# Unit 0 of a DLRM tower: six tables by unsplit fp32 matmuls, two gathers fewer

## The diff under test

In unit 0, tables 0 to 4 and the added table are multiplied as the raw fp32 data, by one fp32 matmul a chunk instead of two fp32r ones; tables 5 to 9 stay split. The added table is not gathered in unit 0 any more (one gather fewer in each half unit), and its load and its ids stand ahead of the weights' loads. The low halves of tables 0 to 4 are made behind unit 0's one-hot pieces, since they overwrite the raw data. ScalarE's high halves come in the order 5, 6, 0, 1, 2, 3, 7, 8, 9, 4.

```diff
@@ -80,10 +80,11 @@
     GRING = 2
     HOTS = 4
     OFTEN = EXTRA_UNITS
+    WHOLE = 5
 
     assert UNIT == 2 and N1 == 4 and N2 == 2 and NH % PER_ROW == 0
     assert ZC * ZR == PAIRS and HR == 128 and PC * PIECES == HC and GB * M <= BANK and FR <= FP
-    assert min(OFTEN, default=2) >= 1
+    assert 0 in OFTEN and len(OFTEN) > 1
 
     def is_last(j):
         return j == UNITS - 1
@@ -135,12 +136,16 @@
             after[end] += l1[1:2] + following[1:2] + rows[NB + 1:NB + 2] + l1[2:] + rows[NB + 2:NB + 3]
         else:
             after[end] += following[:2] + rows[NB:NB + 2 if last else NB + 3]
-        found = []
+        found = [("split", o) for o in SPLITS[:2]] if i == 0 else []
         for o in tables:
             found += [("held", o)]
+            if i == 0 and o + 2 < len(SPLITS):
+                found += [("split", SPLITS[o + 2])]
             if o + 2 <= end:
                 found += hot_steps(o + 2)
             found += after[o]
+        if i == 0:
+            found += [("low", o) for o in range(WHOLE)]
         rest = following[2:]
         if whole:
             return found + gram[:HALF] + [("parts", 0)] + rows[-1:] + rest + l2 + gram[HALF:] + l3
@@ -149,6 +154,8 @@
         found += gram[:HALF - 1] + rows[-1:] + rest + gram[HALF - 1:HALF]
         return found + [("weights low", 0), ("parts", 0)] + gram[HALF:]
 
+    SPLITS = [WHOLE, WHOLE + 1, *range(WHOLE - 1), *range(WHOLE + 2, NH), WHOLE - 1]
+    high_nth = {o: n for n, o in enumerate(SPLITS)}
     plan = [steps(i) for i in range(UNITS)]
 
 
@@ -431,12 +438,12 @@
                 load_table(sp, o)
                 if o == AHEAD:
                     sp.dma_start(idx[:, UNIT:, :], ids_g[:, UNIT:, :]).then_inc(other_ids_in, 16)
+            sp.dma_start(often_raw[:], often.rearrange("p (c d) -> p c d", c=EC)).then_inc(often_in, 16)
+            load_ids_rows(0, NH // PER_ROW)
             load_dense(0)
             for i in range(UNITS):
                 if i == 0:
                     weights()
-                    if OFTEN:
-                        sp.dma_start(often_raw[:], often.rearrange("p (c d) -> p c d", c=EC)).then_inc(often_in, 16)
                 if not is_last(i):
                     for p in range(NH // PER_ROW):
                         load_ids_rows(i + 1, p)
@@ -498,14 +505,19 @@
             def table(i, o):
                 if o % 2 == 0:
                     bank_free(i, ("held", o // 2))
+                raw = i == 0 and (o < WHOLE or o == EXTRA)
+                if raw:
+                    pe.wait_ge(often_in if o == EXTRA else held_in[o], 16)
+                elif i == 0:
+                    pe.wait_ge(held_split, o - WHOLE + 1)
+                elif i == 1 and o < WHOLE:
+                    pe.wait_ge(held_split, NH - WHOLE + o + 1)
+                elif o == EXTRA and i == OFTEN[1]:
+                    pe.wait_ge(often_split, 1)
                 if o == EXTRA:
-                    if i == min(OFTEN):
-                        pe.wait_ge(often_split, 1)
-                    high, low = often_h, often_l
+                    high, low, whole = often_h, often_l, often_raw
                 else:
-                    if i == 0:
-                        pe.wait_ge(held_split, o + 1)
-                    high, low = held_h[:, o, :, :], held_l[:, o, :, :]
+                    high, low, whole = (part[:, o, :, :] for part in (held_h, held_l, held_raw))
                 dst = ps_feat[:, slot_of(i, ("held", o // 2)), (o % 2) * UC:(o % 2 + 1) * UC]
                 pieces = pieces_of(o)
                 for q, (first, count) in enumerate(pieces):
@@ -514,6 +526,10 @@
                     for c in range(count):
                         moving = hot[:, n % HOTS, c, :]
                         ends = q == len(pieces) - 1 and c == count - 1
+                        if raw:
+                            ins = nc.tensor.matmul(dst, whole[:, first + c, :], moving.bitcast(fp32),
+                                                   start=q == 0 and c == 0, stop=ends)
+                            continue
                         nc.tensor.matmul(dst, high[:, first + c, :], moving, start=q == 0 and c == 0, stop=False)
                         ins = nc.tensor.matmul(dst, low[:, first + c, :], moving, start=False, stop=ends)
                     ins.then_inc(hot_used, 1)
@@ -521,7 +537,7 @@
             def products(i, b):
                 if b % HALF == 0:
                     if i == 0:
-                        pe.wait_ge(held_split, NH)
+                        pe.wait_ge(held_split, NH - WHOLE)
                     h = b // HALF
                     pe.wait_ge(act_out, max(n for (u, kind, k), n in copy_nth.items()
                                             if u == i and (kind != "rows" or k // NB <= h)) + 1)
@@ -647,8 +663,8 @@
         def _(act):
             def table_raw(o):
 
-                if o - 2 >= DIRECT:
-                    act.wait_ge(held_split, o - 1)
+                if o - 2 >= WHOLE:
+                    act.wait_ge(held_split, o - 1 - WHOLE)
                 act.wait_ge(held_in[o], 16)
                 nc.scalar.copy(ps_raw[o % 2], held_raw[:, o, :, :].rearrange("p c d -> p (c d)")).then_inc(raw_copied, 1)
 
@@ -727,19 +743,16 @@
                         dense_part(i)
                     elif kind in ("z", "l1", "l2"):
                         later(i - 1, kind, k)
-                    elif kind == "hot" and k[1] == 0 and i == 0 and k[0] + 1 < NH:
-                        table_high(k[0] + 1)
-                        table_raw(k[0] + 1)
+                    elif kind == "split":
+                        table_high(k)
+                        if k >= WHOLE:
+                            table_raw(k)
 
             for o in range(AHEAD):
                 load_table(act, o)
             act.wait_ge(cleared, 3)
             nc.scalar.copy(h1_x[:, 1, 0:1], ones[:])
             bias_ones(0)
-            for o in range(3):
-                table_high(o)
-                if o >= DIRECT:
-                    table_raw(o)
             unit(0)
             act.wait_ge(small_in, 32)
             for i in range(1, UNITS):
@@ -766,12 +779,13 @@
             nc.vector.memset(feat[:, :, F:FP], 0.0).then_inc(cleared, 1)
 
             def table_low(o):
-                dve.wait_ge(held_high, o + 1)
-                if o < DIRECT:
+                dve.wait_ge(held_high, high_nth[o] + 1)
+                if o < WHOLE:
+                    dve.wait_ge(hot_used, hot_nth[0, o, PIECES - 1] + 1)
                     nc.vector.tensor_tensor(held_l[:, o, :, :], held_raw[:, o, :, :], held_h[:, o, :, :].bitcast(fp32),
                                             ALU.subtract).then_inc(held_split, 1)
                 else:
-                    dve.wait_ge(raw_copied, o - DIRECT + 1)
+                    dve.wait_ge(raw_copied, o - WHOLE + 1)
                     nc.vector.tensor_tensor(held_l[:, o, :, :].rearrange("p c d -> p (c d)"), ps_raw[o % 2],
                                             held_h[:, o, :, :].rearrange("p c d -> p (c d)").bitcast(fp32),
                                             ALU.subtract).then_inc(held_split, 1)
@@ -846,15 +860,18 @@
             def unit(i):
                 for kind, k in plan[i]:
                     if kind == "hot":
-                        if i == 0 and k[1] == 0:
+                        if i == 0 and k[1] == 0 and WHOLE <= k[0] < NH:
                             table_low(k[0])
                         one_hot(i, *k)
+                    elif kind == "low":
+                        table_low(k)
                     elif kind == "next hot":
                         if not is_last(i):
                             one_hot(i + 1, *k)
                     elif kind == "weights low":
                         if OFTEN:
                             dve.wait_ge(often_high, 1)
+                            dve.wait_ge(hot_used, last_piece(0, EXTRA) + 1)
                             nc.vector.tensor_tensor(often_l[:], often_raw[:], often_h[:].bitcast(fp32), ALU.subtract
                                                     ).then_inc(often_split, 1)
                         for n in range(NW):
@@ -870,7 +887,6 @@
             for o in range(2):
                 for q in range(PIECES):
                     one_hot(0, o, q)
-                table_low(o)
             unit(0)
             dve.wait_ge(small_in, 32)
             for i in range(1, UNITS):
@@ -890,7 +906,7 @@
 
 SAMPLES = 256
 HELD = 10
-EXTRA_UNITS = (1, 3, 5, 7)
+EXTRA_UNITS = (0, 1, 3, 5, 7)
 
 
 def kernel(**inputs):
```

## The computation

```python
e = jnp.stack([tbl_0[ids[:, 0]], ..., tbl_25[ids[:, 25]]], axis=1)       # (2048, 26, 128)
combined = jnp.concatenate([e, r_dense_x[:, None, :]], axis=1)           # (2048, 27, 128)
interact = jnp.einsum('bfd,bgd->bfg', combined, combined)
z = interact[:, triu_i, triu_j]                                          # i < j: 351 columns
h = jnp.concatenate([z, r_dense_x], axis=1)
h = jnp.maximum(h @ W_top1 + b_top1, 0.0)                                # 512
h = jnp.maximum(h @ W_top2 + b_top2, 0.0)                                # 256
y = h @ W_top3
```

## Where the time went without the edit

| what | before |
|---|---|
| time, median of three | 353.39 us |
| time of the profiled execution | 353.78 us |
| its span | 352.0 us |
| mean granted TensorE clock | 0.999 |
| TensorE matmul busy | 328.3 us (93%) |
| TensorE weight load busy | 317.1 us (90%) |
| VectorE busy | 249.9 us (71%) |
| ScalarE busy | 155.9 us (44%) |
| GpSimd busy | 238.5 us (68%) |

### Profiler output for the unedited kernel

The page is one execution under the profiler, slowest core; times in us unless marked ns, Lnnn a source line. Parts: engine busy times, 40 slices in busy tenths (PEclk is TensorE's granted clock), DMA queues, the critical chain, the costliest instruction groups (busy, mean ns, idle before and its releaser), DMA issues.

```text
span 352.0 us, 9899 instructions
## 1 busy us (share of the span) xinstructions
PE 328.3 (93%) x4250; PEld 317.1 (90%) x4250; DVE 249.9 (71%) x283; ACT 155.9 (44%) x288; POOL 238.5 (68%) x255
## 2 busy tenths in 40 slices
PE   0697789999999999999999999999999999998897
PEld 0686679999999999999999999999999999988895
DVE  4999998982599547993499646994489636991133
ACT  4597752335424452334524353334523453345422
POOL 5777777777777777777777777777777777770000
PEclk9999999999999999999999999999999999999999
DMA  7999526552356325452257425461256524420310
GB/s 217 367 342 323 138 80 162 147 146 56 80 151 193 99 69 142 108 189 55 69 156 192 106 69 133 110 197 55 69 145 150 160 59 112 125 64 11 89 44 2
DMA packets 32844, 45.59 MB, mean 130 GB/s; under 512 B 18744, under 2 KB 20928, under 8 KB 32800
## 3 DMA queue, kind: packets, MB, share of 16 engines
q1 hardware_dynamic: 23946, 27.13, 26.6%
q0 software_dynamic: 7936, 16.27, 17.4%
q10 hardware_dynamic: 918, 1.56, 1.3%
HBM read 38.73 MB, written 6.20 MB: 128 GB/s over the span
## 4 chain that ended last, share of the span: by engine, by line
PE 84%; POOL 9%; issue 3%; DMA 2%; ACT 1%; ACTq 0%; DVE 0%; POOLq 0%
PE ps_feat L517 21%; PE ps_feat L518 20%; PE ps_gram L534 15%; PE ps_mix L554 11%; POOL emb L468 9%; PE ps_feat L494 7%; PE ps_mix L589 5%; PE ps_mix L594 1%; PE ps_feat L554 1%; PE ps_mix L607 1%; DMA emb<-in_tbl,idx 1%; DMA idx<-in_ids 1%; ACT feat L674 0%; ACTq L376 0%; PE ps_gram L554 0%
## 5 line engine op out<-in xcount | busy, mean ns | idle before, releaser
L468 POOL DMA_INDIRECT emb<-in_tbl,idx x248 | 237.8, 959 | 77.8 <-issue 73.8
L793 DVE TENSOR_TENSOR hot<-ids_row,ps_rows 128x1024 fp32r<-128x1024 int32 (+1 forms) x172 | 196.7, 1199 | 9.9 <-PE ps_feat L518 6.1
L517 PE MATMUL ps_feat<-hot,held_h 128*128 128x256 f32 x640 | 161.6, 292 | 15.3 <-DVE held_l L771 10.2
L518 PE MATMUL ps_feat<-hot,held_l 128*128 128x256 f32 x640 | 156.9, 284 | 0.0
L517 PEld LDWEIGHTS ps_feat<-hot,held_h 128*128 128x128 f32 x640 | 123.2, 192 | 19.7 <-issue 15.7
L518 PEld LDWEIGHTS ps_feat<-hot,held_l 128*128 128x128 f32 x640 | 123.5, 193 | 0.0
L674 ACT COPY feat<-ps_feat 128x512 f32<-128x512 f32 (+2 forms) x108 | 65.1, 615 | 120.4 <-PE ps_feat L518 65.4
L534 PEld LDWEIGHTS ps_gram<-feat 128*56 128x56 f32 x2048 | 54.8, 132 | 4.3 <-ACT feat L674 2.1
L534 PE MATMUL ps_gram<-feat 128*56 128x56 f32 x2048 | 57.0, 216 | 1.7 <-ACT feat L674 1.7
L693 ACT COPY gram<-ps_gram 120x432 f32<-120x432 f32 x64 | 33.2, 519 | 22.4 <-PE ps_gram L534 19.6
L494 PE MATMUL ps_feat<-ident,emb 128*128 128x128 f32 x248 | 37.4, 274 | 3.5 <-DMA emb<-in_tbl,idx 3.5
(11 more groups left out here) (117 smaller groups left out, 288.7 us busy)
## 6 DMA issues: line engine op xcount, KB each, us to landing
ids_row<-in_ids_h SPq DMA_DIRECT2D x40, 256.0 KB, 4.4
products_dram<-gram SPq DMA_DIRECT2D x30, 189.0 KB
held_raw<-in_held SPq DMA_DIRECT2D x8, 512.0 KB, 11.4
emb<-in_tbl,idx POOLq DMA_INDIRECT x248
z_raw<-products_dram SPq DMA_DIRECT2D x84, 26.0 KB
held_raw<-in_held ACTq DMA_DIRECT2D x2, 512.0 KB, 4.6
dense<-in_dense_t SPq DMA_DIRECT2D x8, 128.0 KB
w1z_raw<-in_W_top SPq DMA_DIRECT2D x3, 234.0 KB
```

What stands on the lines that cost most here:

```text
L468: pool.indirect_dma_start(emb[:, h, f, :], None, table, bass.IndirectOffsetOnAxis(ap=idx[:, i * UNIT + h, f:f + 1].bitcast(u32), axis=0),) ...
L517: nc.tensor.matmul(dst, high[:, first + c, :], moving, start=q == 0 and c == 0, stop=False)
L518: ins = nc.tensor.matmul(dst, low[:, first + c, :], moving, start=False, stop=ends)
L793: nc.vector.tensor_tensor(hot[:, n % HOTS, 0:count, :], bass.AP(ids_row, o * UC, [[SLOTS * UC, HR], [0, count], [1, UC]]), row_nums[:, num ...
```

## On the chip

Run time went up by 2.9%.

| | before | after |
|---|---|---|
| median | 353.72 us (4 executions, 352.66 to 354.98) | 364.38 us (4 executions, 361.91 to 365.84) |
| ratio | | 1.0293, 95% interval 1.026 to 1.0326 |
| profiled execution, its span | 353.78, 352.0 us | 364.88, 363.1 us |
| TensorE matmul busy | 328.3 us | 342.5 us |
| VectorE busy | 249.9 us | 253.3 us |

The change costs 10.7 us. The first signs are in the waits up to 80 us: engine and line, what it waited for, us in total, how often, the longest.

The account below looks back on a forecast made before the run. It took TensorE to set the end from unit 0's last gathers on, any delay into unit 1 staying: 3.7 us late in unit 0 + 1.5 waiting - 0.8 for mis-stacking = 4.4, so 357.8 us, range 354.5 to 360.5.

Parts of the forecast that it names:

- the end of table 9's pieces near 42.2 us: In unit 0, tables 5 to 9 at VectorE's pace, 3.4 us each, end table 9's pieces near 42.2 instead of 41.2.
- forecast 57: End of unit 0: TensorE's part of the added table ends near 48, transposes and batches bring 57, 3.7 us late.
- TensorE's wait in unit 1: Table 2's first piece in unit 1 is there near 62.5 us; TensorE waits for it some 1.5 us more.
- the sum: Total delay: 3.7 us for unit 0, plus 1.5 us waiting in unit 1, minus 0.8 us, giving 4.4 us.
- 0.8 us: Amount taken off the total delay for what the prediction may mis-stack.
- the price of an fp32 chunk: On TensorE in unit 0, estimated 0.44 us against 2 x 0.114 split; forty chunks of tables 0 to 4 add 8.5.
- the two gathers give nothing: Two gathers removed, about 1.25 us each, bring the last rows near 45.5, but unit 0 still ends 3.7 us late.
- the late low halves lengthen VectorE's tail on the path: Behind unit 0's one-hots, VectorE's tail grows from 6.2 us by five low halves, 5.7 us.
- The strongest way to the other side: Earlier raw starts and fp32 chunks much under 0.44 us let the last rows' landing set unit 0's end: 351 us.

## Looking back

### Why the prediction was wrong

The main cause of the measured 10.7 us: VectorE, which had 2.47 us to spare before, started the first one-hot piece that TensorE lacks in unit 1 (that of table 2) 11.3 us later, at 65.86 instead of 54.54 us, and from there nothing gives time back. Across seven kernels, in which that start was moved by the order of the high halves, by the added table and by the low halves, the span moved with it within 0.3 us.

The parts of the 11.3 us, read from the traces: 8.0 us more of VectorE waiting for TensorE to free a one-hot piece (10.5 instead of 2.5), and about 2.85 us for the added table's three pieces (seven pieces in a row took 7.46 us, four 4.61). The rest is 0.5 us; pieces made singly take 1.22 us, in a row 1.14 each. The five low halves of tables 0 to 4 are the same work, some 5.7 us, in both kernels. Before, they stood in the stage in which VectorE now waits; moved behind all pieces, they no longer fill that time.

That the kernel becomes slower was foreseen (357.8 us); the size was not (364.4). Of the added 10.7 us the forecast had 4.4.

- **The step that failed: the end of table 9's pieces near 42.2 us.** It came from two limits alone, the four one-hot buffers that TensorE has to free and VectorE's pace. Measured: 46.6 (VectorE began them at 44.30, and 2 x 1.14 is their time). The prediction left ScalarE out. ScalarE works its list in order, and the change puts the high halves of tables 5 and 6 at its head. It stood 15.55 us until table 5 landed, and emptied no PSUM bank of features until 24.3 us. TensorE ran out of its three banks and stood 4.15 us, and VectorE 5.92. With the high halves in the order 0 to 3, 5 to 9, 4 and nothing else changed, table 9's pieces ended at 42.1 us, unit 0 at 56.9 (forecast 57), and the time was 360.8 us: by the medians the order is worth 3.6 us. The order stood in the diff.
- **Also too small: TensorE's wait in unit 1, 1.5 us in the sum.** Even with the high halves in order the kernel was 6.8 us late, and unit 0 only 3.7: some 3.1 us are lost in unit 1. The visible gaps are 1.5 us (1.28 and 0.25); the rest is pace. After the first gap TensorE's groups of transposes come 4.52 us apart, as fast as VectorE makes pieces, instead of 4.27. The forecast had the piece itself right: there near 62.5 us, measured 61.30 + 1.14 = 62.4 (high halves in order). Before, it was there at 54.54 + 1.14 = 55.7, so the piece was 6.8 us late and the kernel too; the sum counted 3.7 + 1.5 for it. And 0.8 us were taken off that sum with no row behind it.
- **What held: the price of an fp32 chunk.** It was estimated at 0.44 us; 16 chunks took 6.91 us from their first start to the next group's (22.23 to 29.14, high halves in order), 0.43 each, against 2 x 0.114 split. The working was thin: from 128 columns at 0.11 us to 256 columns the width gives a factor of two, and the other factor of two, an fp32 matmul's two records, was left unsaid. The Trainium skill, FP8 and Floating Point Precision, TensorE Precision Notes, counts four passes for true fp32; this case's trace agrees in that a chunk costs 3.8 times the 0.114 us of one fp32r matmul of the same size.
- **What held: the two gathers give nothing.** In the changed kernel TensorE waited for no gather in its first 120 us (3.5 us before). With the high halves in order and the added table gathered in unit 0 again, the kernel was 2.8 us faster (360.8 to 357.9), in spite of two gathers more: the added table had cost three one-hot pieces and 4.4 us of TensorE.
- **What held: the late low halves lengthen VectorE's tail on the path.** With the high halves in order, leaving all five out gave back 3.4 us (360.8 to 357.4). Moving four of them into VectorE's waits while TensorE works the raw tables gave back 2.9 (to 357.9) with all work kept, which shows that most of what they cost is their place. The Trainium skill, Perfetto Trace Analysis, Optimization Strategy, says that interleaving stretches in which different engines are the busiest may help; these 2.9 us agree.
- **The strongest way to the other side** was that fp32 chunks cost much less than 0.44 us, so that the last rows' landing alone sets unit 0's end, and the time is 351 us. Its condition was not met: a chunk cost 0.43. Where the added table is gathered, unit 0 did end as early as before (52.7 us against 53.3), and it was no gain, as VectorE's tail then set the start of unit 1 (TensorE stood 2.87 us, time 357.9 us). No run took the gathers off and kept the chunks cheap, so 351 us itself is not tested.

With the order, the added table and the late low halves all taken away (these left out, not moved), the kernel took 353.8 us, that of before (ratio 0.9998, 0.9972 to 1.0024). In that order of removal they are worth 3.6, 2.8 and 4.2 us. How much of the first is the clock and how much the stall is not separated by a run. The trace shows tables 3 and 4 at 8.76 us after the stall instead of 7.07, 1.7 us more. Of the four executions of the changed kernel the one with a granted clock of 1.000 throughout took 361.9 us, only 0.9 above the slowest with the high halves in order (361.0); those at 0.991 to 0.995 took 363.9 to 365.8. So the clock may be the larger part of the 3.6, but how long the stall was in that execution is not on record.

### What to carry to other kernels

When work is put off on one engine, draw that engine's own timeline to the first thing that the next stage needs from it, with its new waits. Work that is only moved still costs if it leaves a stretch where the engine then idles and joins one where it is late: 2.9 us here for four low halves. Date the first thing the next stage needs, before and after, and take that difference as the price, not the one gap it makes: here 6.8 us against a gap of 1.3. And where an engine does several jobs from one list, look at what each first step of the new list waits for, and at who needs the jobs behind it: a high half that TensorE first used at 34.9 us held up bank copies that it needed at 21.

### What the runs showed of the hardware

TensorE's first raw table took 5.25 to 6.52 us in the six kernels that have one, where a later one took 3.5, although the granted clock reads 1.00 there. In the kernel before, too, the first table's matmuls start 0.21 us apart, and those after 16 us 0.12 apart, at the same reading. So an early start on raw tables brought less than their later pace says.

After 4.15 us of idle time in the changed kernel, and in the 2.87 us of idle time of the one with the added table gathered, the granted clock fell. It read 0.52, 0.50, 0.50 and 0.77 in the stretches of 1 us from 26 to 30 us in the first (idle from 21.35 to 25.50), and 0.73, 0.50, 0.50 and 0.57 from 59 to 63 us in the second (idle from 57.19 to 60.06). 0.50 is 1.2 GHz, 1.00 is 2.4. The Trainium skill, TensorE: Matmul & The Clock Gate, What's actually happening, names these two levels, and the traces agree.

VectorE's operations on 128x1024 (one-hot pieces and low halves) take 1.22 us alone, and 1.14 us from start to start in a row.
